# Sorted expert layer of a two-block kernel: 128-slot tiles replaced by pairs of 64-slot tiles, with the down product turned

## The chip, the cores and the metric

The kernel runs on one core of one Trainium2 chip. The metric is device microseconds of one execution; lower is better. The core has TensorE (PE), which multiplies and transposes into eight PSUM banks of 512 fp32 columns, and VectorE (DVE), ScalarE (ACT), GpSimd (POOL) and SyncE (SP), whose queue issues the DMA transfers. Each engine runs its own instruction list in order and waits for the others by semaphores. PE's clock is granted at one of two levels, 1.2 and 2.4 GHz; the profile gives it as 0.50 or 1.00, or a mean of these over a stretch.

## What is computed

Two batches of 512 tokens with 128 features go through four blocks. The last of them, the subject here, is a top-1 expert layer with 8 experts (128 to 512 to 128):

```python
logits = x_flat @ w_gate + b_gate
route_p = jnp.max(softmax(logits), -1); route_idx = jnp.argmax(probs, -1)
h = relu(einsum('nd,edm->enm', x_flat, W1) + b1[:, None, :])
y = einsum('enm,emd->end', h, W2) + b2[:, None, :]
out = y[route_idx, arange(n)] * route_p[:, None]      # gated and added to the residual
```

The blocks before it are a cross attention, a top-2 expert layer in which every expert sees every token, and an eight-head cross attention whose work is cut into four quarters (numbered 0 to 3, two for each batch). Every matrix product of large size is made of three fp16 products (high*high, high*low, low*high); one such triple is the helper `mm3`.

## The kernel before

For the last layer the tokens of a batch are sorted by expert into slots. Slots come in tiles, each tile belongs to one expert, and an expert's last tile may be partly empty. With tiles of 128 slots a batch of 512 tokens needs at most 4 + 8 - 1 = 11 tiles (`TS`); which expert a tile has is known only at run time. The stages are:

1. `gate`, `ranks`, `bases`, `positions`: DVE finds each token's expert, PE counts ranks by matmul, DVE makes each token's slot, the expert of each tile (`tile_expert_int`) and the rows that select its bias (`tile_is_expert`).
2. `onehots` and `gather`: for each group of tiles (`GROUPS`) and each 128 tokens k, a one-hot matrix (line 238, by DVE or POOL) and two matmuls (lines 844, 845) that bring the tokens to their slots, with `sorted_hi` on ACT and `sorted_lo` on DVE as the fp16 halves.
3. For every tile SP reads the expert's number and copies that expert's 512 KB of split weights inside SBUF into one of `NW` = 4 buffers (line 303).
4. `up1`: one bias matmul of 512 columns (line 860) and 4 chunks of `mm3` (lines 603 to 605) with the weights stationary and 128 slots as columns. ACT makes the relu (`hidden_hi`, line 574), DVE its low half (`hidden_lo`, line 1254).
5. `down1`: the hidden values are the stationary operand and the weights move (lines 875 to 878), so the result has the slots in partitions. ACT and DVE split it (`y1_hi`, `y1_lo`), and `give_back` multiplies it with a one-hot (`return_onehot`, line 1224) of 512 token columns (lines 888, 890), adding into the batch's bank.
6. `returned_T`, `turn_back`, `last_out`: the sum is copied, turned by PE, scaled and added to the residual, and stored.

PE's order in the loop over the 22 tiles is `up1(t + 1)`, a piece of `gather` where the table `GATHER` has one, `down1(t)`, `give_back(t - 1)`. Between them stand the last quarter of the attention (`turn1(3)` in tile 0, `mix1(3)` in tile 2) and what leads from it to the routing of batch 1: residual, statistics and normalisation (`stats(3, 1)` on DVE, `rstd` on POOL, `apply(3, 1)` on ACT), `transpose_z` in tile 4, `logits` in tile 5, `gate` in tile 6, `ranks` in tile 6, `bases` in 7, `positions` in 8, `onehots(4)` and `pos_diag` in 9. Where PE has nothing to do and the clock matters, `keep_busy` (line 610) issues matmuls that nobody reads; there is none in the loop over the tiles.

The helper for one-hots and the order of PE's loop, as they were:

```python
def on_pool(g, k):
    return k in ((), (), (2, 3), range(K))[g] if g < NG else g > NG
...
for t in range(TILES):
    if t + 1 < TILES:
        up1(t + 1)
    if t in GATHER:
        gather(*GATHER[t])
    down1(t)
    if t:
        give_back(t - 1)
```

## Time and profile before

| | us |
|---|---|
| median of 3 runs (range) | 166.48 (166.36 to 166.74) |
| the profiled execution | 166.47 |
| its span, first to last instruction | 164.7 |
| PE busy in the span | 139.6 (85%) |
| DVE busy | 117.4 (71%) |
| POOL busy | 84.9 (52%) |
| ACT busy | 82.1 (50%) |

The span is what the rows of the profile cover; 1.8 us lie around it. Busy time is a share over stages with different limits, so it is read by stage. A matmul's row gives its start and a modelled duration with the way through the array in it; in a train of matmuls the distance between starts is what each costs. Only four-pass fp32 matmuls and transposes are marked f32.

### The profile page before, as it was taken

To read this page: it belongs to the slowest core of one execution; us is meant where nothing else is said; L and a number is where in the kernel's file an instruction comes from. 1 tells how busy PE (TensorE), PEld (TensorE's weight loads), DVE (VectorE), ACT (ScalarE), POOL (GpSimd) and SP (SyncE) were. 2 spreads that over 40 slices of the span, in tenths; PEclk is the share of its full clock that TensorE was granted. 3 is DMA by queue.
4 is the path that set the end of the run, shared out by engine and by line. 5 is a ranking of instruction groups with operands and counts; after the bars stand their busy time and mean duration, and the time that the engine had idled before them with its cause. 6 is when DMAs were issued, how large, how long until landed. Compare 5 with 4: busy or idle time off the path is not lost.

```text
span 164.7 us, 3657 instructions
## 1 busy us (share of the span) xinstructions
PE 139.6 (85%) x1318; PEld 93.6 (57%) x1318; DVE 117.4 (71%) x390; ACT 82.1 (50%) x201; POOL 84.9 (52%) x84
## 2 busy tenths in 40 slices
PE   6689999967998875866795966699999899999991
PEld 2275866344674442733553625567788677778850
DVE  1688983999449935879377899769499876755542
ACT  3036369756796469353819006162944445344421
POOL 1644723946973566667749579602021999800000
PEclk9955559999999999999999699999999999999999
DMA  5999920000000000000000029433543663556301
GB/s 154 338 426 429 432 96 0 0 0 4 2 0 0 4 0 0 0 8 0 0 0 0 0 94 381 166 127 131 203 183 131 257 251 135 229 220 253 133 0 64
DMA packets 5057, 19.97 MB, mean 121 GB/s; under 512 B 560, under 2 KB 1200, under 8 KB 4528
## 3 DMA queue, kind: packets, MB, share of 16 engines
q1 hardware_dynamic: 5040, 19.75, 30.6%
q8 instruction: 10, 0.16, 0.4%
q14 instruction: 7, 0.06, 0.1%
HBM read 7.69 MB, written 0.52 MB: 50 GB/s over the span
## 4 chain that ended last, share of the span: by engine, by line
PE 39%; DVE 36%; ACT 13%; issue 4%; POOL 3%; DMA 2%; DVEq 0%; ACTq 0%; POOLq 0%
PE bank L610 6%; ACT expert_out L486 4%; PE bank L603 4%; ACT z L413 3%; PE bank L605 3%; PE bank L604 3%; DVE stats L948 3%; DVE hidden_lo L1102 3%; DVE hidden_lo L1254 3%; POOL rstd L329 3%; DVE w L238 2%; PE bank L664 2%; PE bank L888 2%; PE bank L860 2%; PE bank L626 2%
## 5 line engine op out<-in xcount | busy, mean ns | idle before, releaser
L610 PE MATMUL bank<-ones 128*128 128x512 f16 x105 | 30.1, 429 | 3.4 <-ACT expert_out L486 2.2
L238 POOL TENSOR_SCALAR w<-slot_row,pos 128x512 f16<-128x512 f16 (+1 forms) x18 | 26.3, 1478 | 9.0 <-DVE pos L1197 9.0
L363 POOL TENSOR_TENSOR x_res<-x_res,expert_out 128x512 f32<-128x512 f32 x16 | 20.8, 1298 | 14.0 <-ACT expert_out L486 13.0
L1254 DVE SCALAR_TENSOR_TENSOR hidden_lo<-bank,hidden_hi 128x512 f16<-128x512 f32 x22 | 15.1, 688 | 13.5 <-ACT hidden_hi L574 13.4
L574 ACT ACTIVATE hidden_hi<-bank 128x512 f16<-128x512 f32 x22 | 13.1, 596 | 21.4 <-PE bank L605 21.4
L341 POOL TENSOR_TENSOR w_split<-w,w_split 128x512 f16<-128x512 f32 x16 | 18.6, 1182 | 3.6 <-ACT w_split L424 3.6
L610 PEld LDWEIGHTS bank<-ones 128*128 128x128 f16 x105 | 10.6, 107 | 15.0 <-issue 6.2
L329 POOL TENSOR_TENSOR rstd<-var_eps,minus_half 128x4 f32<-128x4 f32 x8 | 8.2, 1020 | 20.9 <-DVE var_eps L957 17.0
L1102 DVE SCALAR_TENSOR_TENSOR hidden_lo<-bank,hidden_hi 128x512 f16<-128x512 f32 x16 | 11.0, 687 | 9.3 <-ACT hidden_hi L477 9.3
L875 PE MATMUL bank<-tile_weights,hidden_hi 128*128 128x128 f16 x88 | 15.9, 219 | 0.4 <-DVE hidden_lo L1254 0.3
L603 PE MATMUL bank<-w_hi,hidden_hi 128*128 128x128 f16 x64 | 11.5, 220 | 5.4 <-DVE hidden_lo L1102 5.4
L876 PE MATMUL bank<-tile_weights,hidden_lo 128*128 128x128 f16 x88 | 15.9, 219 | 0.0
L877 PE MATMUL bank<-tile_weights,hidden_hi 128*128 128x128 f16 x88 | 15.9, 219 | 0.0
L605 PE MATMUL bank<-sorted_hi,tile_weights 128*128 128x128 f16 x88 | 15.9, 219 | 0.0
L604 PE MATMUL bank<-sorted_lo,tile_weights 128*128 128x128 f16 x88 | 15.9, 219 | 0.0
L603 PE MATMUL bank<-sorted_hi,tile_weights 128*128 128x128 f16 x88 | 15.9, 219 | 0.0
L486 ACT ACTIVATE expert_out<-bank,expert_gate 128x128 f32<-128x128 f32 x44 | 12.7, 386 | 3.3 <-DVE expert_gate L1096 3.1
L413 ACT ACTIVATE z<-x_res,minus_mean_rstd,rstd 128x128 f32<-128x128 f32 x24 | 9.9, 481 | 7.9 <-POOL minus_mean_rstd L332 7.9
L603 PEld LDWEIGHTS bank<-w_hi,hidden_hi 128*128 128x128 f16 x64 | 6.2, 98 | 9.7 <-DVE hidden_lo L1102 9.1
L605 PE MATMUL bank<-w_hi,hidden_lo 128*128 128x128 f16 x64 | 11.5, 219 | 0.0
L604 PE MATMUL bank<-w_lo,hidden_hi 128*128 128x128 f16 x64 | 11.5, 219 | 0.0
L844 PE MATMUL bank<-w,z_hi 128*128 128x512 f16 (+2 forms) x32 | 9.4, 314 | 1.9 <-DVE w L238 1.9
(192 smaller groups left out, 398.9 us busy)
## 6 DMA issues: line engine op xcount, KB each, us to landing
tile_weights<-w_split SPq DMA_DIRECT2D x22, 512.0 KB, 3.2
w<-in_w_dram SPq DMA_DIRECT2D x2, 2048.0 KB, 15.1
w<-in_w_dram SPq DMA_DIRECT2D x1, 1024.0 KB, 7.5
attn_weights<-in_attn_dram SPq DMA_DIRECT2D x1, 1024.0 KB, 9.5
x_res<-in_x_dram SPq DMA_DIRECT2D x2, 256.0 KB, 4.1
early<-in_early_dram SPq DMA_DIRECT2D x1, 384.0 KB, 3.7
out_dram<-x_res SPq DMA_DIRECT2D x1, 256.0 KB, 3.4
out_dram<-x_res SPq DMA_DIRECT2D x2, 128.0 KB, 1.7
```

The lines of the kernel that those rows point to most:

```text
L238: return eng.tensor_scalar(G[:, t, a:b], iotas[:, a:b], pos[:, t:t + 1], None, ALU.is_equal)
L341: pool.tensor_tensor(w1_part(i, 1), w1f[:, i * F1:(i + 1) * F1], w1_part(i, 0), ALU.subtract).then_inc(s("w1_lo"), 1)
L363: pool.tensor_tensor(half(x, b), half(x, b), yg[:, u % 3, :].rearrange("p (k d) -> p k d", k=K), ALU.add).then_inc(s("x2"), 1)
L486: last = a.activation(yg[:, u % 3, k * D:(k + 1) * D], y0_bank[u % 3][:, k * D:(k + 1) * D], ACT.Copy, scale=gt[:, b * K + k, e:e + 1])
L603: mm(out_ap, sh, mh, start=start, stop=False, skip_group_check=True)
L604: mm(out_ap, sh, ml, start=False, stop=False, skip_group_check=True)
L605: return mm(out_ap, sl, mh, start=False, stop=stop, skip_group_check=True)
L610: mm(bank[at][:, :], ones16[:, :], ones16[:, :].unsqueeze(1).to_broadcast([P, 4, P]), start=True, stop=True, skip_group_check=True)
L875: mm(bank[y1_bank(t)][:, 0:D], hc, wh, start=c == 0, stop=False, skip_group_check=True)
L876: mm(bank[y1_bank(t)][:, 0:D], lc, wh, start=False, stop=False, skip_group_check=True)
L1102: v.scalar_tensor_tensor(hl[:, u % 3, :], h0_bank[u % 3][:, :], 0.0, hh[:, u % 3, :], ALU.max, ALU.subtract).then_inc(s("h_lo"), 1)
L1254: v.scalar_tensor_tensor(hl[:, t % 2, :], h1_bank[t % 2][:, :], 0.0, hh[:, t % 2, :], ALU.max, ALU.subtract).then_inc(s("h1_lo"), 1)
```

## The change

Tiles become 64 slots wide. A batch has 8 + 7 = 15 of them: the first tile of each expert stands at a fixed place (tile e belongs to expert e), and 7 more (`TO`) take what is over 64 tokens of an expert, at run time as before. Two tiles make a step, the eighth step of a batch has one, so there are 8 steps a batch (`TS`) and 16 in all. What follows from it:

- `up1` has one bias matmul for both tiles and, for each tile, 12 matmuls with 64 columns; `down1` has a bias matmul of 128 columns and, for each tile, 12 matmuls of 64 columns, with the weights now stationary and the hidden values moving. Its result has features in partitions, so ACT copies it (`yT_copy`) and PE turns it (`turn_sorted`, an fp32 transpose) before `y1_hi`, `y1_lo` and `give_back`, which runs a step later than before.
- The 8 fixed tiles read their weights from `w1_split` directly and their bias rows from a table made early (`sel0`). Only the 7 others of a batch are copied, 14 copies in place of 22, into 6 buffers in place of 4.
- Slots a batch go from 1408 to 960, the groups for `gather` from 128, 256, 512 and 512 slots to 128, 256, 384 and 192.
- The routing arithmetic has three more small DVE operations for each batch, and two are added early.
- The work between the tiles is put at other steps, `up1` of batch 1's first step is issued only after batch 0's last `down1`, and both first groups of batch 1 get their one-hots from DVE there.

```diff
-        TS = K + X - 1
-        S = TS * P
-        GROUPS = ((0, 1), (1, 3), (3, 7), (7, 11))
+        W = 64
+        TO = N // W - 1
+        TT = X + TO
+        S = TT * W
+        TS = X
+        GROUPS = ((0, 1), (1, 3), (3, 6), (6, 8))
-        NW = 4
+        NW = 6
-            return k in ((), (), (2, 3), range(K))[g] if g < NG else g > NG
+            return k in ((), (), (2, 3), range(K))[g] if g < NG else g > NG + 1
...
+            for i in range(B * TO):
+                b, j = i // TO, i % TO
+                if j == 0:
+                    sp.wait_ge(s("tile_expert"), b + 1)
+                e = nc.sync.value_load(texi[0:1, b * (TO + 1) + j:b * (TO + 1) + j + 1], min_val=0, max_val=X - 1)
+                if i >= NW:
+                    before = i - NW
+                    sp.wait_ge(s("yT_ps"), before // TO * TS + (X + before % TO) // 2 + 1)
+                sp.dma_start(wt[:, i % NW], w1s[:, bass.ds(e, 1)]).then_inc(s(f"weights_in{i % NW}"), 16)
...
+            def yT_copy(t):
+                act.wait_ge(s("yT_ps"), t + 1)
+                if t >= 2:
+                    act.wait_ge(s("y1_ps"), t - 1)
+                a.copy(yc[:, t % 2, :], yT_bank[:, 0:P]).then_inc(s("yT_copy"), 1)
...
+            def weights(t, i, layer, part, c):
+                if i < X:
+                    return w1s[:, i, layer, part, c * P:(c + 1) * P]
+                return wt[:, over_load(t, i) % NW, layer, part, c * P:(c + 1) * P]
...
+                for i in tiles(t):
+                    if i >= X:
+                        pe.wait_ge(s(f"weights_in{over_load(t, i) % NW}"), 16 * (over_load(t, i) // NW + 1))
+                    for c in range(M1):
+                        last = mm3(h[:, c, i % 2, :], weights(t, i, 0, 0, c), weights(t, i, 0, 1, c),
+                                   zsh[:, g % 2, o:o + W], zsl[:, g % 2, o:o + W], start=False)
...
+                for i in tiles(t):
+                    y = yT_bank[:, i % 2 * W:(i % 2 + 1) * W]
+                    for c in range(M1):
+                        wh, wl = (weights(t, i, 1, part, c) for part in range(2))
+                        o = c * P + i % 2 * W
+                        last = mm3(y, wh, wl, hh[:, t % 2, o:o + W], hl[:, t % 2, o:o + W], start=False, stop=c == M1 - 1)
+                last.then_inc(s("yT_ps"), 1)
+
+            def turn_sorted(t):
+                pe.wait_ge(s("yT_copy"), t + 1)
+                if t:
+                    pe.wait_ge(s("y1_lo"), t)
+                else:
+                    pe.wait_ge(s("shift1"), 4)
+                tr(y1_bank[:, 0:D], yc[:, t % 2, :], ident[:, :]).then_inc(s("y1_ps"), 1)
...
             for t in range(TILES):
-                if t + 1 < TILES:
+                if (t + 1) % TS:
                     up1(t + 1)
+                if t == 6:
+                    ranks(1)
                 if t in GATHER:
                     gather(*GATHER[t])
                 down1(t)
                 if t:
-                    give_back(t - 1)
+                    turn_sorted(t - 1)
+                if t > 1:
+                    give_back(t - 2)
                 if t == 0:
                     turn1(3)
-                if t == 2:
+                if t == 1:
                     mix1(3)
+                if t == 3:
+                    transpose_z(3, 1)
                 if t == 4:
-                    transpose_z(3, 1)
-                if t == 5:
                     logits(3, 1)
-                if t == 6:
-                    ranks(1)
-                if t == 9:
+                if t == TS - 1:
+                    gather(NG, 0, K)
+                    gather(NG + 1, 0, K)
                     pos_rows(1)
-                if t == TS + 1:
+                    up1(TS)
+                if t == TS + 2:
                     turn_back(0)
+            turn_sorted(TILES - 1)
+            give_back(TILES - 2)
             give_back(TILES - 1)
             turn_back(1)
```

On DVE and ACT the same work is put at earlier steps: `divide1(3)` at step 0, `probs1` at 1, `out1(3)` and `stats(3, 1)` at 2, `apply(3, 1)` at 3, the transposed copies at 4, `gate(1, 1)` at 5, `bases(1)` and `positions(1)` at 6, `onehots` and `pos_diag` at 7.

PE, one tile late in batch 1 before the change: the bias matmul, the first triple of `up1`, the first triple and the bias of `down1`, and `give_back` (bank1 is the batch's sum, `b12_hi_lo` the biases).

```order
L860 MATMUL bank6<-tile_is_expert,b12_hi_lo 128x512 [waits weights_in1]
L603 MATMUL bank6<-sorted_hi,tile_weights 128x128
L604 MATMUL bank6<-sorted_lo,tile_weights 128x128
L605 MATMUL bank6<-sorted_hi,tile_weights 128x128
...
L875 MATMUL bank7<-tile_weights,hidden_hi 128x128 [waits y1_lo,h1_lo]
L876 MATMUL bank7<-tile_weights,hidden_lo 128x128
L877 MATMUL bank7<-tile_weights,hidden_hi 128x128
...
L878 MATMUL bank7<-b12_hi_lo,tile_is_expert 128x128
L888 MATMUL bank1<-return_onehot,sorted_out 128x512 [waits y1_hi,return_onehot]
L890 MATMUL bank1<-return_onehot,sorted_out 128x512 [waits y1_lo]
```

PE, one step late in batch 1 after the change; left out are the other matmuls of the two tiles, which read the same.

```order
L897 MATMUL bank6<-tile_is_expert,b12_hi_lo 128x512
L627 MATMUL bank6<-sorted_hi,tile_weights 128x64 [waits weights_in3]
L628 MATMUL bank6<-sorted_lo,tile_weights 128x64
...
L627 MATMUL bank6<-sorted_hi,tile_weights 128x64 [waits weights_in4]
...
L913 MATMUL bank7<-tile_is_expert,b12_hi_lo 128x128 [waits yT_copy,h1_lo]
L627 MATMUL bank7<-hidden_hi,tile_weights 128x64
L628 MATMUL bank7<-hidden_lo,tile_weights 128x64
...
L930 MATMUL bank2<-early,sorted_out_T 128x128 [waits y1_lo,yT_copy]
L939 MATMUL bank1<-return_onehot,sorted_out 128x512 [waits y1_hi,return_onehot]
L941 MATMUL bank1<-return_onehot,sorted_out 128x512 [waits y1_lo]
```

A step has 48 matmuls of 64 columns where a tile had 24 of 128, the weights are the second operand (the stationary one) in both products, and a transpose stands ahead of the give-back.

DVE, from the last step before batch 1's one-hots to its first sorted group, before the change (x4 is four instructions that read alike):

```order
L1254 SCALAR_TENSOR_TENSOR hidden_lo<-bank,hidden_hi 128x512 [waits h1_hi,pos]
L1228 TENSOR_TENSOR sorted_out<-bank,sorted_out 128x128 [waits y1_hi]
L1224 TENSOR_SCALAR return_onehot<-pos_row,slot_col 128x512 [waits returned]
L238 TENSOR_SCALAR w<-slot_row,pos 128x128 x4
L1211 TENSOR_SCALAR pos_diag<-ident,pos 128x128 x4
L1254 SCALAR_TENSOR_TENSOR hidden_lo<-bank,hidden_hi 128x512 [waits h1_hi]
L1217 TENSOR_TENSOR sorted_lo<-bank,sorted_hi 128x128 [waits sorted_hi]
```

And after it (line 246 is the one-hot, 1273 the diagonal, 1279 `sorted_lo`, 1319 `hidden_lo`):

```order
L1319 SCALAR_TENSOR_TENSOR hidden_lo<-bank,hidden_hi 128x512 [waits h1_hi,pos]
L1290 TENSOR_TENSOR sorted_out<-bank,sorted_out 128x128 [waits y1_hi]
L1286 TENSOR_SCALAR return_onehot<-pos_row,slot_col 128x512 [waits returned]
L246 TENSOR_SCALAR w<-slot_row,pos 128x128 x4
L246 TENSOR_SCALAR w<-slot_row,pos 128x256 x4
L1273 TENSOR_SCALAR pos_diag<-ident,pos 128x128 x4
L1279 TENSOR_TENSOR sorted_lo<-bank,sorted_hi 128x128 [waits sorted_hi]
L1279 TENSOR_TENSOR sorted_lo<-bank,sorted_hi 128x256 [waits sorted_hi]
L1319 SCALAR_TENSOR_TENSOR hidden_lo<-bank,hidden_hi 128x512 [waits h1_hi]
```

The four wider one-hots, which POOL made before, stand on DVE ahead of the diagonal, and no step's `hidden_lo` stands between the diagonal and the sorted groups.

## Rows read from the trace of the kernel before

**Rows 1.** The page's first line: span and instructions.

```profile
span 164.7 us, 3657 instructions
```

**Rows 2.** Busy time by stretch: length, PE, PEld, DVE, ACT, POOL busy, PEclk, DMA.

```profile
104.00:108.00 4.00, 2.75 (x31) 2.15 (x32) 2.76 (x6) 1.17 (x3) 1.52 (x1) 1.00 0.33 131
152.00:156.00 4.00, 4.00 (x57) 3.20 (x55) 2.21 (x7) 1.69 (x4) 0.00 (x0) 1.00 0.40 154
```

**Rows 3.** Timeline of PE, one late tile: start, duration, instruction.

```profile
151.92 0.38 PE L860 MATMUL bank<-tile_is_expert,b_hi_lo 128*128 128x512 f16 x1
152.13 0.22 PE L603 MATMUL bank<-sorted_hi,tile_weights 128*128 128x128 f16 x1
...
153.53 0.38 PE L888 MATMUL bank<-return_onehot,sorted_out 128*128 128x512 f16 x1
...
153.96 0.38 PE L860 MATMUL bank<-tile_is_expert,b_hi_lo 128*128 128x512 f16 x1
```

**Rows 4.** PE's short matmuls: 8 columns (first, last), 32 columns, that stretch's clock.

```profile
120.46 0.17 PE L603 MATMUL bank<-router_hi,zT_hi 128*128 128x8 f16 x1
...
120.74 0.17 PE L605 MATMUL bank<-router_hi,zT_lo 128*128 128x8 f16 x1
...
13.41 0.19 PE L604 MATMUL bank<-kq_lo,zT_hi 128*128 128x32 f16 x1
...
13.68 0.19 PE L605 MATMUL bank<-kq_hi,zT_lo 128*128 128x32 f16 x1
...
12.00:14.00 2.00, 2.00 (x18) 1.43 (x18) 1.59 (x5) 0.82 (x3) 1.42 (x3) 0.50 1.03 432
```

**Rows 5.** Timeline of PE, four fp32 transposes and the next matmul.

```profile
117.67 0.60 PE L626 MATMUL bank<-early,z 128*128 128x128 f32 x4
118.11 0.38 PE L860 MATMUL bank<-tile_is_expert,b_hi_lo 128*128 128x512 f16 x1
```

**Rows 6.** Groups by line: count, busy us, mean ns, idle before them.

```profile
L574 ACT ACTIVATE hidden_hi<-bank 128x512 f16<-128x512 f32 x22 | 13.1, 596 | 21.4 <-PE bank L605 21.4
L1254 DVE SCALAR_TENSOR_TENSOR hidden_lo<-bank,hidden_hi 128x512 f16<-128x512 f32 x22 | 15.1, 688 | 13.5 <-ACT hidden_hi L574 13.4
```

**Rows 7.** Timelines of DVE, PE and ACT: from attention's last quarter to batch 1.

```profile
102.50 0.75 DVE L1224 TENSOR_SCALAR return_onehot<-pos_row,slot_col 128x512 f16<-128x512 f16 x1
...
105.25 0.66 PE L758 MATMUL bank<-early,probs 128*128 128x128 f32 x4 [1.25 <-DVE probs L1018]
...
112.06 0.42 DVE L1128 TENSOR_TENSOR x_res<-bank,x_res 128x256 f32<-128x256 f32 x1
...
115.51 0.49 ACT L413 ACTIVATE z<-x_res,minus_mean_rstd,rstd 128x128 f32<-128x128 f32 x1 [0.71 <-POOL minus_mean_rstd L332]
...
121.00 0.18 DVE L1064 TENSOR_TENSOR logits<-bank,late 128x32 f32<-128x32 f32 x1
...
127.99 1.01 DVE L238 TENSOR_SCALAR w<-slot_row,pos 128x128 f16<-128x128 f16 x4
...
130.72 0.38 PE L860 MATMUL bank<-tile_is_expert,b_hi_lo 128*128 128x512 f16 x1
```

**Rows 8.** Timeline of DVE: batch 0's one-hots, four of 128 and four of 256.

```profile
95.71 2.67 DVE L238 TENSOR_SCALAR w<-slot_row,pos 128x128 f16<-128x128 f16 x8
```

**Rows 9.** Busy time by stretch, as in rows 2, ahead of the sorted layer.

```profile
87.24:90.30 3.06, 1.27 (x8) 0.84 (x9) 2.10 (x4) 3.06 (x8) 3.06 (x3) 1.00 0.00 0
90.30:93.80 3.50, 3.50 (x34) 2.40 (x35) 3.08 (x19) 0.45 (x2) 2.68 (x3) 0.51 0.00 0
95.00:100.00 5.00, 3.00 (x24) 1.50 (x23) 4.97 (x21) 0.72 (x3) 4.25 (x3) 1.00 0.44 176
```

**Rows 10.** The weight copies of line 303: issue to landing.

```profile
DMA to landing us min/median/max: 2.9/3.2/5.1
```

**Rows 11.** Timeline of PE: the last give-back's second matmul.

```profile
160.08 0.39 PE L890 MATMUL bank<-return_onehot,sorted_out 128*128 128x512 f16 x1
```

**Rows 12.** Timeline of DVE: the instruction behind the early table work.

```profile
27.11 0.69 DVE L969 TENSOR_TENSOR zT_lo<-bank,zT_hi 128x512 f16<-128x512 f32 x1 [2.15 <-ACT zT_hi L406]
```

More of the change, by code:

```diff
@@ L216, in on_pool, with tiles @@
         def on_pool(g, k):
-            return k in ((), (), (2, 3), range(K))[g] if g < NG else g > NG
+            return k in ((), (), (2, 3), range(K))[g] if g < NG else g > NG + 1
         def slots(g):
-            return GROUPS[g % NG][0] * P, GROUPS[g % NG][1] * P
-        GATHER = {0: (2, 0, 2), 1: (2, 2, 4), 3: (3, 0, 2), 4: (3, 2, 4), 9: (4, 0, 4), 10: (5, 0, 4),
-                  11: (6, 0, 2), 12: (6, 2, 4), 14: (7, 0, 2), 15: (7, 2, 4)}
-        SORTED = {2: 2, 5: 3, 10: 4, 11: 5, 13: 6, 16: 7}
+            return GROUPS[g % NG][0] * P, min(GROUPS[g % NG][1] * P, S)
+        def tiles(t):
+            return range(2 * (t % TS), min(2 * (t % TS) + 2, TT))
+        GATHER = {0: (2, 0, 2), 1: (2, 2, 4), 2: (3, 0, 2), 3: (3, 2, 4),
+                  TS: (6, 0, 2), TS + 1: (6, 2, 4), TS + 2: (7, 0, 2), TS + 3: (7, 2, 4)}
+        SORTED = {2: 2, 4: 3, TS + 2: 6, TS + 4: 7}
         TILES = B * TS
@@ L256, in gated_blocks_kernel @@
         turned_bank = ((bank[0],), (bank[4], bank[5]))
-        def y1_bank(t):
-            return 2 if t >= TS and t % 2 else 7
+        yT_bank, y1_bank = bank[7], bank[2]
         def gather_bank(g):
@@ L271, in last_user, with over_load @@
             return next((j for j in range(i - 1, -1, -1) if which(j) == which(i)), None)
+        def over_load(t, i):
+            return t // TS * TO + i - X
         W1_EARLY = 7
@@ L296, in _ @@
             sp.wait_ge(s("w1_lo"), W1S)
[L297 to L306 removed]
+            for i in range(B * TO):
[7 more added lines that the diff above has]
+                sp.dma_start(wt[:, i % NW], w1s[:, bass.ds(e, 1)]).then_inc(s(f"weights_in{i % NW}"), 16)
+            sp.wait_ge(s("x4"), 1)
+            sp.dma_start(tok(out, 0), half(x, 0)).then_inc(s("stored"), 16)
             for part, (k0, k1) in enumerate(END_PARTS[1]):
@@ L559, in y1_hi @@
                     act.wait_ge(s("returned"), t - 1)
-                a.copy(yhl[:, t % 2, 0, :], bank[y1_bank(t)][:, 0:D]).then_inc(s("y1_hi"), 1)
+                a.copy(yhl[:, t % 2, 0, :], y1_bank[:, 0:D]).then_inc(s("y1_hi"), 1)
             def returned_T(b):
@@ L856, in up1 @@
                     pe.wait_ge(s("x3"), 3)
-                pe.wait_ge(s(f"weights_in{t % NW}"), 16 * (t // NW + 1))
                 if t % TS == GROUPS[g % NG][0]:
                     pe.wait_ge(s("sorted_lo"), g + 1)
-                mm(h1_bank[t % 2][:, :].rearrange("p (c n) -> p c n", c=M1), b12s[:, 0:P], bc(sel[:, t // TS, t % TS, :], [BR, M1, P]),
+                h = h1_bank[t % 2][:, :].rearrange("p (c i n) -> p c i n", c=M1, i=2)
+                mm(h, b12s[:, 0:P], selected(t).rearrange("p i c -> p c i").unsqueeze(3).to_broadcast([BR, M1, 2, W]),
                    start=True, stop=False, skip_group_check=True)
-                for c in range(M1):
-                    wh, wl = (wt[:, t % NW, 0, part, c * P:(c + 1) * P] for part in range(2))
-                    last = mm3(h1_bank[t % 2][:, c * P:(c + 1) * P], wh, wl, zsh[:, g % 2, o:o + P], zsl[:, g % 2, o:o + P], start=False)
+                for i in tiles(t):
+                    o = i * W - GROUPS[g % NG][0] * P
+                    if i >= X:
[3 more added lines that the diff above has]
+                                   zsh[:, g % 2, o:o + W], zsl[:, g % 2, o:o + W], start=False)
                 last.then_inc(s("h1_ps"), 1)
```

142 lines of the change are left out of this document (77 added, 65 removed).

## The prediction

> **What bounds the kernel now.** The first row gives what the sum is made against: a span of 164.7 us [rows 1], in an execution of 166.47 us, so 1.8 us lie around the span; the median of the three runs is 166.48, the same. Busy shares of the whole say little here, so I read the sorted layer stretch by stretch. Late in it, at 152 to 156, PE is busy all of the time and DVE little more than half [rows 2]: there PE's train of work is the bound. Early in it, at 104 to 108, neither is full [rows 2]: there a chain through DVE, ACT and PE sets the pace, from the last quarter of the attention to the routing of batch 1 [rows 7]. So the layer has two parts, to be costed apart. Part one runs until batch 1's first `up1` starts at 130.72 [rows 7]. Part two runs from there to the second matmul of the last `give_back` at 160.08 [rows 11], 29.36 us. What follows 160.08 (copy, turn, residual, store) is left alone by the change and moves with it.
>
> **PE's price of a step.** A late tile takes 153.96 - 151.92 = 2.04 us [rows 3]: 0.21 for the bias, 0.43 for the two give-back matmuls, and from 152.13 to 153.53 1.40 for 25 matmuls of 128 columns, 0.056 each. What a matmul with 64 columns and a weight load of its own costs, no row shows. It cannot be more than the 0.056 of 128 columns, nor less than the 8-column matmuls of the router, each also with its load: 0.28 us for 11, 0.0255 each [rows 4]. The nearest row is the 32-column one at half clock: 0.27 for 10, 0.027 each, clock 0.50 in that stretch [rows 4]; 32 columns at 1.2 GHz stream as long as 64 at 2.4. So I take 0.028. The Trainium skill, "TensorE: Matmul & The Clock Gate", section "LDWEIGHTS (loading the stationary operand)", says that a load takes its column count over 1.2 GHz, 107 ns for 128 columns; by that rule a step's 48 loads alone would be 5.1 us and the change a heavy loss. This case's trace disagrees with it already at 0.056 and 0.0255 a pair.
>
> A full step is then 0.21 + 24 x 0.028 = 0.88 for `up1`, 0.056 + 0.67 = 0.73 for `down1`, 0.43 for give-back, and one fp32 transpose: four take 118.11 - 117.67 = 0.44 [rows 5], so 0.11, with 0.15 (a fourth of 0.60) as upper bound. Together 2.15 us for two tiles. A step with one tile is 0.55 + 0.39 + 0.54 = 1.48. The relu (0.60) and its low half (0.69) [rows 6] lie between a step's `up1` and its `down1`; PE meanwhile has the previous `down1`, turn and give-back and the next `up1`, about 2.1 us, so they stay hidden. Only where that cover is thin, behind the last step, do the added copy and turn show. A gather matmul of 512 columns costs what the bias does, about 0.215; 384 columns 0.16, 192 columns 0.08.
>
> **Part one: the chain to batch 1.** The routing arithmetic gains three small operations, 0.18 each alone as the one at 121.00 [rows 7], about half of it overlapped; I take 0.35 a batch (0.1 to 0.5). The two early ones fall into DVE's idle 2.15 us before 27.11 [rows 12]: nothing, and 0.3 us if they did not. So batch 0's first steps begin 0.3 later. The division of attention's last quarter no longer stands behind a return one-hot of 0.75 at 102.50 [rows 7], so its transposes start at 105.25 + 0.3 - 0.75 = 104.8. From there PE has transposes 0.5, `up1(2)` 0.88, gather 0.65, `down1(1)` 0.73, a turn 0.11, `mix1(3)` 0.67: end 108.4. Before, another tile and a wait for its sorted group stood in between. DVE still has a low half and a sorted group then, so the residual comes at 108.95, not 112.06: 3.1 earlier. From it to `apply` on ACT the same operations take the same 3.45 (112.06 to 115.51): 112.4. From `apply` to the gate was 5.5 (115.51 to 121.00); PE's train and ACT's copies meet one step less but wait for the same z, and I count 5.6: 118.0. From gate to one-hots was 7.0 (121.00 to 127.99) with three steps' DVE work in between (about 1.05 each, 0.69 of it the low half [rows 6]), now two: 7.0 - 1.05 + 0.35 = 6.3, one-hots at 124.35. Then DVE makes eight, not four, before the diagonal: 2.6 [rows 8] plus 0.9 for the diagonal, 127.85; the position rows on PE and the first sorted group, 0.35: `up1` of batch 1 at 128.2. That is 130.72 - 128.2 = **2.5 us earlier**. The chain could give back all of 3.65 if the new one-hots hid, or nothing if every handover cost 0.2 more.
>
> What PE itself saves in this part is lost in these waits, and so is what POOL and the weight copies save, since neither is late here.
>
> **Part two.** PE's work from 128.2: seven `up1` of 0.88 and one of 0.55, seven `down1` of 0.73 and one of 0.39, nine turns of 0.11 and ten give-backs of 0.43 (two left over from batch 0, and half of the last falls behind the end point), gathers 8 x (0.16 + 0.08) = 1.9, batch 0's turning back 0.44: 19.6. Waits: 0.15 for the third sorted group, and about 1.1 behind the last `down1`, where copy, turn, two splits and two give-backs follow each other with nothing to cover them. So 20.85 against 29.36.
>
> One load is late. The seventh weight copy of batch 1 takes the buffer that the fifth step frees. It is issued after that step's `down1` and lands 2.9 to 3.2 later [rows 10]. PE wants it after turn and give-back (0.54), the next step's four parts (2.15) and a bias (0.21), less 0.2 for the result's way to SP: 2.7 later. A wait of 0.45 (0.2 to 0.6), in which PE has nothing else. Part two is then 21.3, **8.05 us shorter**.
>
> Without the clock the sum is -2.5 - 8.05 = -10.55, so 155.9.
>
> **The clock.** The gate ends at 118.0 + 1.6; the low half behind it and batch 0's last full `down1` with turn and give-back (0.6 + 0.73 + 0.54) end at 121.5. Between that and 128.2 PE has only a one-tile `down1`, a turn, a give-back, 16 gather matmuls and the position rows, 2.4 of 6.7 us, since it waits for DVE; no `keep_busy` stands there. The trace has one such stretch: PE was busy 1.27 of 3.06 us and the clock then fell, to 0.51 over the next 3.5 us [rows 9]; with 3.00 of 5.00 it stayed at 1.00 [rows 9]. I expect it to fall here. That earlier fall lost 3.5 x 0.49 = 1.7 us of matmul time; here part of it falls into PE's waits, so 1.2 (0 to 1.7). **Forecast: 157.1 us**, faster by 9.4.
>
> **The rivals.**
> 1. The clock holds. For it: the 16 gather matmuls come spread out, which may be enough. 155.9.
> 2. Part one gives nothing: batch 1 starts no earlier than 130.72, because DVE's one-hots and diagonal, now in one piece, run against POOL and each handover costs more. For it: 4 extra one-hots of 256. 157.1 + 2.5 = 159.6.
> 3. A 64-column matmul costs as much as one of 128, because loading or feeding instructions binds it. In part two 360 of them (15 tiles of 24) cost 0.028 more, 10.1 us; in part one as many, half of it in waits, 5 us: 157.1 + 15.1 = 172, slower than before. It decides from about 0.046 a matmul on, where the 9.4 are used up. Against it: the 8-column rows at 0.0255 [rows 4]; for it, that no row shows 48 such pairs in one train. The load rule cited above would put it at still more.
> 4. Better: the clock holds, part one gives 3.65 and the loads are in time: 154.2.
>
> **How the numbers follow.** Forecast 0.45, clock holds 0.25, part one gives nothing 0.13, 64 columns as dear as 128 0.07, better 0.10. The likeliest one's own range, with 0 to 1.7 for the clock, 0.6 either way on the chain, and up to 0.6 for the turns (16 x 0.04), is 155.3 to 158.6. The range 153.9 to 160.0 takes in all but rival 3 and some of the worst of rival 2. Two measurements of this kernel can be told apart from 0.2% on, 0.3 us. Only rival 3 or several of the others' worst ends are slower: 0.08; no change 0.01; faster 0.91.
>
> **What would show it.** In the changed kernel's timeline: 64-column matmuls starting 0.028 apart (0.056 shows rival 3); a late full step of 2.15 between bias matmuls; the residual near 109, the gate near 118, batch 1's one-hots near 124.4 and its first bias matmul near 128 (130.7 shows rival 2); PEclk at 0.5 for some 2 to 3 us around 125 to 131 (1.00 shows rival 1); PE waiting for a weight copy once, in the last step of batch 1. Wrong altogether would be a wait that I have not counted inside the steady steps, where the transpose puts ACT and DVE twice into a step's loop.

## The result, and the profile after

The changed kernel takes 155.41 us (median of 4 runs, 154.65 to 156.27); the kernel before, beside it on the same chip, 166.61 (166.36 to 167.57). The ratio is 0.932, with a 95% interval of 0.925 to 0.939: faster by 11.2 us. The profiled execution took 156.27 us, its span is 154.5, so 1.8 us lie around it, as before. All rows below are of that execution, and my sum stood for 157.1.

The page's first line, for [rows 1]; then busy time by stretch, with the columns of [rows 2]: the two stretches that answer to those, and the five microseconds around the start of batch 1, for the clock of [rows 9].

```profile
span 154.5 us, 3977 instructions
```

```profile
104.00:108.00 4.00, 3.59 (x73) 3.12 (x71) 3.17 (x7) 2.36 (x6) 0.00 (x0) 1.00 0.76 299
...
123.00:124.00 1.00, 0.73 (x14) 0.73 (x15) 1.00 (x4) 0.00 (x0) 1.00 (x2) 0.71 0.00 0
124.00:125.00 1.00, 1.00 (x5) 0.40 (x4) 1.00 (x5) 0.00 (x0) 1.00 (x1) 0.50 0.66 266
125.00:126.00 1.00, 1.00 (x10) 0.99 (x9) 1.00 (x5) 0.00 (x0) 1.00 (x2) 0.50 1.04 418
126.00:127.00 1.00, 1.00 (x8) 0.72 (x7) 1.00 (x5) 0.27 (x1) 1.00 (x2) 0.58 0.95 377
127.00:128.00 1.00, 0.75 (x9) 0.43 (x7) 0.76 (x4) 0.37 (x1) 1.00 (x2) 1.00 1.02 410
140.00:144.00 4.00, 4.00 (x95) 3.27 (x94) 2.26 (x7) 1.64 (x6) 0.00 (x0) 1.00 0.13 49
```

PE is still busy all of the time late in the layer, but with 95 matmuls in 4 us where it had 57. Around the start of batch 1 its clock falls to 0.50, the lower of its two levels (1.2 GHz), while DVE is busy without a pause.

The timeline of PE, one late full step (two tiles of 64 slots), for [rows 3]:

```profile
140.46 0.38 PE L897 MATMUL bank<-tile_is_expert,b_hi_lo 128*128 128x512 f16 x1
140.68 0.19 PE L627 MATMUL bank<-sorted_hi,tile_weights 128*128 128x64 f16 x1
...
141.38 0.22 PE L913 MATMUL bank<-tile_is_expert,b_hi_lo 128*128 128x128 f16 x1
...
142.13 0.31 PE L930 MATMUL bank<-early,sorted_out_T 128*128 128x128 f32 x1
142.28 0.38 PE L939 MATMUL bank<-return_onehot,sorted_out 128*128 128x512 f16 x1
...
142.71 0.38 PE L897 MATMUL bank<-tile_is_expert,b_hi_lo 128*128 128x512 f16 x1
```

From 140.68 to 141.38 stand 24 matmuls of 64 columns: 0.70 / 24 = 0.029 each. The step takes 142.71 - 140.46 = 2.25 us: `up1` 0.92, `down1` 0.75, the turn 0.15, give-back 0.43. One tile of 128 slots took 2.04 before [rows 3], and a batch had eleven of them; now it has seven full steps and one with a single tile.

The timelines of DVE and PE along the chain to batch 1 and at the end, for [rows 7, 8, 11]; a bracket is idle time and what ended it:

```profile
108.42 0.42 DVE L1188 TENSOR_TENSOR x_res<-bank,x_res 128x256 f32<-128x256 f32 x1
...
117.14 0.18 DVE L1124 TENSOR_TENSOR logits<-bank,late 128x32 f32<-128x32 f32 x1
...
123.84 2.54 DVE L246 TENSOR_SCALAR w<-slot_row,pos 128x128 f16<-128x128 f16 x8
126.04 1.54 DVE L1273 TENSOR_SCALAR pos_diag<-ident,pos 128x128 f16<-128x128 f16 x4
...
127.63 0.40 PE L852 MATMUL bank<-pos_diag,ones 128*128 128x128 f16 x4 [0.25 <-DVE pos_diag L1273]
127.87 0.38 PE L897 MATMUL bank<-row_of_expert,b_hi_lo 128*128 128x512 f16 x1
...
149.89 0.39 PE L941 MATMUL bank<-return_onehot,sorted_out 128*128 128x512 f16 x1
```

Batch 1's first bias matmul stands at 127.87, before at 130.72: 2.85 earlier. From there to the last give-back it is 22.02 us, before 29.36: 7.34 shorter. What follows is 154.5 - 149.89 = 4.61 (before 4.62). So the whole difference of the two profiled executions, 10.2 us, lies in the two parts of the prediction.

The weight loads of the copied tiles (durations in ns: lowest, median, highest), then who waited for the copies and their landing times, for [rows 10]:

```profile
L627 PEld LDWEIGHTS bank<-sorted_hi,tile_weights x56: 96/98/98, 110.7 to 145.7; 128*128 128x128 f16 x56
...
  PEld bank L627: 1.3, 2
  PE bank L627: 0.2, 1
...
DMA to landing us min/median/max: 2.9/4.3/5.2
```

### The profile page after: what moved, and what is told of

It reads as the page before. It is cut to its first block, busy times and chain, and to the rows that moved or that the text cites. A ratio compares the mean times of both kernels' runs of the same rounds, so it can differ in the third digit from the quotient of the medians.

```text
span 154.5 us, 3977 instructions
## 1 busy us (share of the span) xinstructions
PE 123.8 (80%) x1502; PEld 82.2 (53%) x1502; DVE 111.4 (72%) x382; ACT 78.7 (51%) x205; POOL 72.0 (47%) x80
## 4 chain that ended last, share of the span: by engine, by line
DVE 46%; PE 21%; ACT 14%; DMA 6%; issue 6%; POOL 5%; DVEq 0%; ACTq 0%; SPq 0%; POOLq 0%
ACT z L424 5%; DVE stats L1006 4%; DMA tile_weights<-w_split 4%; ACT expert_out L497 4%; POOL rstd L340 3%; PE bank L627 3%; DVE w L246 3%; PE bank L634 3%; DVE hidden_lo L1162 3%; PE bank L629 3%; PE bank L628 3%; DVE mean_var L1009 2%; DVE z L1022 2%; DVE hidden_lo L1319 2%; DVE scores_shifted L1068 2%
## 5 line engine op out<-in xcount | busy, mean ns | idle before, releaser
L634 PE MATMUL bank<-ones 128*128 128x512 f16 x105 | 28.9, 416 | 3.5 <-ACT expert_out L497 2.2
L1319 DVE SCALAR_TENSOR_TENSOR hidden_lo<-bank,hidden_hi 128x512 f16<-128x512 f32 x16 | 11.0, 687 | 9.4 <-ACT hidden_hi L594 9.3
L1162 DVE SCALAR_TENSOR_TENSOR hidden_lo<-bank,hidden_hi 128x512 f16<-128x512 f32 x16 | 11.0, 687 | 9.3 <-ACT hidden_hi L488 9.3
L246 POOL TENSOR_SCALAR w<-slot_row,pos 128x192 f16<-128x192 f16 (+1 forms) x14 | 13.7, 993 | 8.7 <-DVE pos L1259 8.7
L594 ACT ACTIVATE hidden_hi<-bank 128x512 f16<-128x512 f32 x16 | 9.6, 600 | 12.6 <-PE bank L629 12.6
L650 PE MATMUL bank<-early,z 128*128 128x128 f32 x32 | 5.6, 302 | 5.8 <-ACT z L424 3.4
L488 ACT ACTIVATE hidden_hi<-bank 128x512 f16<-128x512 f32 x16 | 9.8, 613 | 0.1
L435 ACT CAST w_split<-w 128x512 f16<-128x512 f32 x16 | 9.6, 623 | 0.0
L868 PE MATMUL bank<-w,z_hi 128*128 128x128 f16 (+3 forms) x32 | 8.3, 290 | 1.2 <-DVE w L246 1.1
L650 PEld LDWEIGHTS bank<-early,z 128*128 128x128 f32 x32 | 3.8, 150 | 8.8 <-ACT z L424 5.3
L561 ACT CAST sorted_hi<-bank 128x128 f16<-128x128 f32 (+3 forms) x8 | 2.8, 356 | 10.8 <-PE bank L869 10.7
L417 ACT CAST zT_hi<-bank 128x512 f16<-128x512 f32 x8 | 4.7, 592 | 7.0 <-PE bank L650 7.0
```

The lines of the kernel that those rows point to most:

```text
L246: return eng.tensor_scalar(G[:, t, a:b], iotas[:, a:b], pos[:, t:t + 1], None, ALU.is_equal)
L634: mm(bank[at][:, :], ones16[:, :], ones16[:, :].unsqueeze(1).to_broadcast([P, 4, P]), start=True, stop=True, skip_group_check=True)
L1162: v.scalar_tensor_tensor(hl[:, u % 3, :], h0_bank[u % 3][:, :], 0.0, hh[:, u % 3, :], ALU.max, ALU.subtract).then_inc(s("h_lo"), 1)
L1319: v.scalar_tensor_tensor(hl[:, t % 2, :], h1_bank[t % 2][:, :], 0.0, hh[:, t % 2, :], ALU.max, ALU.subtract).then_inc(s("h1_lo"), 1)
```

## The experiments

In the table, "one-hots" is the start of DVE's eight one-hots of batch 1, the next two columns say how far behind it the first and the second bias matmul of batch 1 start, part two is the time from the first of these to the last give-back's second matmul, and the clock is the lowest PEclk of a whole microsecond from 121 to 130, all from the run's own profile. Ratios are to the kernel before on the same chip.

| kernel | one-hots | first, second bias | part two | clock | median us | ratio, 95% |
|---|---|---|---|---|---|---|
| the change | 123.84 | 4.03, 4.94 | 22.02 | 0.50 | 155.41 | .932 (.925-.939) |
| 1 the change again | 123.09 | 4.19, 5.28 | 22.19 | 0.50 | 156.01 | .937 (.934-.941) |
| 2 seven buffers | 124.05 | 4.02, 4.93 | 21.73 | 1.00 | 155.31 | .934 (.929-.938) |
| 3 busy boundary | 123.67 | 4.02, 4.93 | 22.02 | 1.00 | 156.02 | .937 (.933-.941) |
| 4 diagonal later | 123.16 | 3.25, 4.75 | 24.66 | 0.50 | 157.66 | .949 (.945-.954) |
| 5 diagonal between | 122.89 | 3.25, 4.86 | 22.70 | 0.50 | 155.41 | .934 (.926-.942) |
| 6 between, seven, busy | 122.02 | 2.83, 3.97 | 21.94 | 1.00 | 154.50 | .929 (.922-.935) |
| 7 not turned | 125.85 | 4.02, 4.94 | 24.07 | 1.00 | 160.96 | .969 (.961-.977) |
| 8 half columns | 124.34 | 4.19, 5.30 | 21.39 | 0.50 | 154.83 | .929 (.922-.936) |
| 9 all copied | 124.38 | 4.02, 4.93 | 27.04 | 1.00 | 161.75 | .969 (.960-.979) |
| 10 GpSimd later | 123.23 | 2.72, 3.64 | 22.21 | 1.00 | 154.62 | .925 (.915-.935) |
| 11 all four | 122.90 | 2.41, 3.55 | 22.15 | 1.00 | 153.74 | .920 (.912-.928) |
| 12 between, busy | 123.65 | 2.83, 3.97 | 22.22 | 1.00 | 154.78 | .924 (.917-.932) |

One-hots of kernels that differ ahead of them by no more than a weight buffer or matmuls that nobody reads stand up to 2 us apart between executions (122.02 to 124.05 in runs 1 to 6), so places are compared behind them, within one trace. The clock differs between executions too: without matmuls added for it, it fell at this place in five (the change, runs 1, 4, 5 and 8) and stayed at 1.00 in four (runs 2, 7, 9 and 10).

**1. The change once more.**

> The changed kernel itself, run beside the next three. Both theories: 154.6 to 156.3 us, as in its first four runs; the spread is the clock's, so the mean granted clock and the span of the single runs should go together (0.98 with about 153 us of span, 0.92 to 0.96 with about 154.3).

156.01 us. Between the runs, mean clock and span do not go together: the highest mean clock, 0.986, belongs to a span of 154.7 us and 0.978 to one of 153.2. The mean clock alone says little of the time.

**2. One weight buffer more.**

```diff
-        NW = 6
+        NW = 7
```

> Seven weight buffers in place of six, so that the last copy of batch 1 no longer waits for a buffer that is freed late. My theory: PE's wait in the last step of batch 1 (0.28 us in the trace) goes, 0.3 us faster than the changed kernel. Rival: the wait is the copy's own way through a busy queue; then 0 and the wait stays.

The view of PE's waits has no row with a DMA any more, and part two is 21.73 us, 0.3 to 0.5 shorter than in the two profiled executions of the change. So the waits for copies were real and are worth that much; the difference of the medians to run 1, 0.7 us, is not resolved by the intervals.

**3. The clock held at the boundary.**

```diff
+                if t == TS - 1:
+                    keep_busy(3, 7)
                 down1(t)
...
                     gather(NG, 0, K)
+                    keep_busy(3, 2)
                     gather(NG + 1, 0, K)
```

> Nine matmuls that nobody reads are put into PE's wait between the batches (seven ahead of the one-tile down product, two between the two gathers), so that the clock should stay at 1.00 there. The theory of the prediction (the fall costs 1.2): 0.8 to 1.2 us faster than the changed kernel, first bias matmul of batch 1 as much earlier. Rival, from the trace: the fall lies in time in which PE waits for DVE's one-hots and diagonal, and costs nothing: 0 to 0.2, first bias matmul of batch 1 at the same distance from the one-hots (4.0 us).

Busy time by stretch of this run, and its timeline of PE:

```profile
124.00:125.00 1.00, 0.78 (x8) 0.35 (x6) 1.00 (x6) 0.00 (x0) 1.00 (x2) 1.00 0.84 340
125.00:126.00 1.00, 0.98 (x8) 0.71 (x9) 1.00 (x5) 0.27 (x1) 1.00 (x1) 1.00 1.02 410
```

```profile
127.45 0.40 PE L852 MATMUL bank<-pos_diag,ones 128*128 128x128 f16 x4 [0.80 <-DVE pos_diag L1276]
127.69 0.38 PE L897 MATMUL bank<-row_of_expert,b_hi_lo 128*128 128x512 f16 x1
```

The clock stays at 1.00, the gathers end earlier, and PE then waits 0.80 us for DVE's diagonal in place of 0.25. The bias matmul stands 4.02 behind the one-hots, as in the change, and the time is that of run 1. Run 2 says the same without an edit at this place: its clock too stayed at 1.00, and its two bias matmuls stand 4.02 and 4.93 behind the one-hots, against 4.03 and 4.94 in the change. So in the profiled execution of the change the fall costs nothing, because DVE ends last either way.

It costs something where it comes later. Busy time by stretch of run 1, the same kernel:

```profile
127.00:128.00 1.00, 1.00 (x17) 0.76 (x17) 0.41 (x1) 0.00 (x0) 1.00 (x2) 0.68 0.83 332
```

There the position rows and the first `up1`, which nothing covers, run partly at half clock: the bias matmuls stand 4.19 and 5.28 behind, so the second is 0.35 later than in run 3. Nor does run 3 alone show that its nine matmuls held the clock, since run 2 held it without them; it stayed at 1.00 in all four executions that have them (runs 3, 6, 11 and 12).

**4. The diagonal a step later.**

```diff
                     onehots(NG + 1)
+                if t == TS:
                     pos_diag(1)
...
-                    pos_rows(1)
                     up1(TS)
+                if t == TS:
+                    pos_rows(1)
```

> The diagonal of batch 1 on DVE and the position rows on PE go one step later, behind the first sorted groups and the first step. My theory (DVE's chain sets when batch 1 starts): its first bias matmul comes 0.9 to 1.2 us earlier behind the one-hots, and the time is 0.8 to 1.2 us below the changed kernel's. Rival (PE at half clock sets it, its gathers being late): 0 to 0.3.

The bias matmul came 0.8 to 0.9 earlier, at the low end of the 0.9 to 1.2 expected, and the whole became 1.6 us slower. The timelines of ACT and PE:

```profile
130.83 0.39 PE L852 MATMUL bank<-pos_diag,ones 128*128 128x128 f16 x4
...
131.25 0.58 ACT L565 CAST pos_row<-bank 128x512 f16<-128x512 f32 x1 [2.22 <-PE bank L852]
131.74 0.60 ACT L594 ACTIVATE hidden_hi<-bank 128x512 f16<-128x512 f32 x1
...
136.04 0.39 PE L897 MATMUL bank<-row_of_expert,b_hi_lo 128*128 128x512 f16 x1 [1.41 <-DVE sorted_lo L1280]
```

ACT works in order. Its copy of the position row still stood in the first step, waited 2.22 us for matmuls that now came late, and the next step's relu waited behind it; the third `up1` then waited for a sorted group. I had moved the producer of that row to a later place and left its consumer where it stood in ACT's list.

**5. The diagonal between the two sorted groups.**

```diff
                     gather(NG + 1, 0, K)
+                    up1(TS)
                     pos_rows(1)
-                    up1(TS)
...
                     sorted_lo(NG)
+                    pos_diag(1)
                     sorted_lo(NG + 1)
...
                     onehots(NG + 1)
-                    pos_diag(1)
```

> The move of the diagonal once more, now without the late wait: on VectorE it stands between the two first differences of batch 1 (where VectorE idled 1.35 us when the diagonal was moved a step later), on TensorE its matmuls stand right behind the first up product of batch 1, and ScalarE is as in the change. My theory: the first up product needs the first difference alone, so its bias matmul comes about 3.2 us behind the one-hots (4.2 in the unchanged kernel), and no wait is moved ahead of ScalarE's work of the next step; of the 1.0 us about 0.4 goes to the diagonal's matmuls, which now stand in the step; time 155.2 to 155.7, ratio .933 to .936. Rival: the second difference, now behind the diagonal, sets the end and the second step starts no earlier: 156.0, ratio .937, as the change itself.

The first bias matmul came 3.25 behind the one-hots, as expected, and no late wait came up. But the second stood 4.86 behind, nearly where the change has it: PE's `up1` and gathers now came last, at half clock. 155.41 us is inside the expected 155.2 to 155.7, but the interval of the ratio also holds run 1.

**6 and 12. The same with the clock held**, in run 6 with seven buffers as well. The edits are those of runs 2, 3 and 5.

> The diagonal between, with seven weight buffers and with the nine matmuls without use at the batch boundary, the version that the runs so far point to. Theory: the gains stand in different places (0.9 of start of batch 1, some 0.3 of waits for copies, and the first up product at full clock, 0.2 to 0.4 us shorter) and add up: 154.0 to 154.8, ratio .925 to .930. Rival: what is gained at the boundary is lost behind it, since the next step waits for VectorE's second difference: 155.3, as with seven buffers alone.

> The diagonal between the two differences and the nine matmuls without use, but six weight buffers: apart from those matmuls the kernel of the fifth run. It asks what the fall of the clock costs once VectorE's diagonal no longer covers it. Theory: in the fifth run the second up product of batch 1 starts 4.86 us behind the one-hots with the clock at 0.50 for most of three microseconds; here the clock stays at 1.00 and that becomes 3.9 to 4.1, and the time falls by as much, 154.5 to 154.9, ratio .927 to .931. Rival: the shorter boundary of the sixth run came from its seventh buffer or from that execution alone: 4.8 again and 155.2 to 155.6.

Busy time by stretch, first of run 5, where the next microsecond has 0.50 too, then of run 12, where the clock is 1.00 throughout; then the two bias matmuls of run 12:

```profile
124.00:125.00 1.00, 1.00 (x9) 0.58 (x7) 1.00 (x5) 0.27 (x1) 1.00 (x2) 0.50 0.99 397
125.00:126.00 1.00, 1.00 (x7) 0.69 (x6) 1.00 (x5) 0.00 (x0) 1.00 (x2) 0.50 1.00 397
```

```profile
125.00:126.00 1.00, 1.00 (x9) 0.72 (x10) 1.00 (x5) 0.27 (x1) 1.00 (x1) 1.00 1.01 406
```

```profile
126.48 0.38 PE L897 MATMUL bank<-row_of_expert,b_hi_lo 128*128 128x512 f16 x1
127.62 0.38 PE L897 MATMUL bank<-row_of_expert,b_hi_lo 128*128 128x512 f16 x1
```

Between the kernels of runs 5 and 12 only the nine matmuls differ, and in their profiles the clock. The second bias matmul moves from 4.86 to 3.97 behind the one-hots: 0.89 us for the clock in these two executions, once the diagonal no longer covers it. Run 6 has the same 3.97, so the buffers have no part in it; run 12's median of 154.78 lies in its expected range. The whole times don't settle it: the intervals of the two ratios overlap.

**7. The down product not turned.**

```diff
-    y = yT_bank[:, i % 2 * W:(i % 2 + 1) * W]
+    y = y1_bank(t)[i % 2 * W:(i % 2 + 1) * W, 0:D]
...
-    last = mm3(y, wh, wl, hh[...], hl[...], ...)
+    last = mm3(y, hh[...], hl[...], wh, wl, ...)
...
-    turn_sorted(t - 1)
```

ACT's copy for the turn goes too, and give-back stands one step behind the down product, as before the change.

> The down product as it was before the change: the hidden tile of 64 slots is the stationary operand and the weights move with 128 columns, so nothing is turned and ScalarE copies nothing for it; tiles of 64, fixed first tiles and everything else stay. My theory: a matmul's price goes with its moving columns, so a full step's down product costs 24 x 0.055 + 0.1 = 1.4 us in place of 0.75 and 0.15 for the turn, 0.5 more in a full step where TensorE is never idle: part two 4 us longer, part one 2 to 4, 161 to 164 in all, ratio .967 to .985. Rival: the steps wait for VectorE and ScalarE anyway, and the turn with its copy costs what it saves: within 1 us of the change.

160.96 us, just under the 161 to 164 that I expected, 5 us over the change. The timeline of PE, one late step:

```profile
144.28 0.38 PE L888 MATMUL bank<-tile_is_expert,b_hi_lo 128*128 128x512 f16 x1
145.29 0.24 PE L907 MATMUL bank<-b_hi_lo,tile_is_expert 128*64 128x128 f16 x2
...
146.61 0.39 PE L924 MATMUL bank<-return_onehot,sorted_out 128*128 128x512 f16 x1
...
147.05 0.38 PE L888 MATMUL bank<-tile_is_expert,b_hi_lo 128*128 128x512 f16 x1
```

The step is 2.77 us, 0.52 more than 2.25. The down product takes 146.61 - 145.29 = 1.32 in place of 0.90 with its turn. Part two grows by 2.05 only: up to the last bias matmul it is 2.86 longer (19.95 us against 17.09), and from there to its end 0.81 shorter (4.12 against 4.93), where no copy and turn follow the last product. Batch 1's one-hots come 2.0 later.

**8. Half the columns.** This kernel leaves out the upper 32 slots of every tile.

```diff
-    zsh[:, g % 2, o:o + W], zsl[:, g % 2, o:o + W]
+    zsh[:, g % 2, o:o + W // 2], zsl[:, g % 2, o:o + W // 2]
```

and the same in the outputs and in the down product.

> Leaves out the upper 32 slots of each tile in the up and down products: 32 moving columns in place of 64, same number of matmuls. It asks how far the price of a matmul still goes with its columns. By the row of the 8-column matmuls (0.0255 apart) against 0.029 for 64 columns, a full step of 48 becomes 0.17 us shorter, part two 1.2 and the whole 1.5 to 2: 154 to 154.5. Rival: the price is that of the columns, 0.0145 each: 0.7 a step, 5 us or more off part two, 149 or less.

The timeline of PE, one late step up to its turn:

```profile
140.81 0.38 PE L897 MATMUL bank<-tile_is_expert,b_hi_lo 128*128 128x512 f16 x1
141.03 0.18 PE L627 MATMUL bank<-sorted_hi,tile_weights 128*128 128x32 f16 x1
...
141.63 0.22 PE L913 MATMUL bank<-tile_is_expert,b_hi_lo 128*128 128x128 f16 x1
...
142.29 0.31 PE L930 MATMUL bank<-early,sorted_out_T 128*128 128x128 f32 x1
```

24 matmuls take 141.63 - 141.03 = 0.60, 0.025 each: half the columns take 14% off, not half. The step's saving is 0.10 + 0.09 = 0.19 us, near the 0.17 expected; of the 1.2 expected in part two 0.6 arrived against the change and 0.8 against run 1, whose clock also came back late. At 64 columns, smaller tiles have next to nothing left to give PE.

**9. The fixed tiles copied too.**

```diff
-    if i < X:
-        return w1s[:, i, layer, part, c * P:(c + 1) * P]
     return wt[:, over_load(t, i) % NW, layer, part, c * P:(c + 1) * P]
...
+    sp.dma_start(wt[:, i % NW], w1s[:, bass.ds(e, 1)] if j >= 0 else w1s[:, j + X:j + X + 1])...
```

> What the fixed first tiles are worth by themselves: here the first eight tiles of each batch get their weights by copies too, as the late ones do (30 copies in place of 14, six buffers as in the change, two tiles of 64 a step). Theory: a step uses up two copies, and the nearest rows put one at about 1.3 us of transfer, so a pair takes 2.6 us where TensorE needs 2.25: each full step waits 0.3 or more for weights, some 2 to 4 us over both batches, 158 to 160, ratio .948 to .96. Rival: three steps of lead hide the copies, and the fixed tiles save no time: within 0.5 us of the change.

161.75 us, worse than the theory's 158 to 160. The timeline of PE, matmuls that waited for a copy in batch 1:

```profile
139.24 0.20 PE L628 MATMUL bank<-sorted_hi,tile_weights 128*128 128x64 f16 x1 [0.17 <-DMA tile_weights<-w_split]
140.51 0.20 PE L628 MATMUL bank<-sorted_hi,tile_weights 128*128 128x64 f16 x1 [0.75 <-DMA tile_weights<-w_split]
...
146.25 0.20 PE L628 MATMUL bank<-sorted_hi,tile_weights 128*128 128x64 f16 x1 [1.09 <-DMA tile_weights<-w_split]
147.52 0.23 PE L628 MATMUL bank<-sorted_hi,tile_weights 128*128 128x64 f16 x1 [0.74 <-DMA tile_weights<-w_split]
```

Where PE waits for both tiles of a step, it gets them 1.27 us apart, so a pair costs 2.54, more than a step of 2.25. PE's view of its waits puts 4.3 us on seven of them over both batches. Keeping the first eight tiles' weights where they are is worth about half of the change's gain; without it the kernel is still faster than before (0.969).

**10. GpSimd's one-hots behind VectorE's.**

```diff
                 pool.wait_ge(s("pos"), b + 1)
+                if b:
+                    pool.wait_ge(s("onehot"), onehots_made(False, NG + 1, K - 1))
```

> The change with one wait more: GpSimd starts its eight one-hots of batch 1 only after VectorE's eight of that batch, not beside them. In the change a one-hot of 128 columns takes VectorE 0.31 us there and a diagonal 0.38, in a stretch in which GpSimd works on the same tile; the diagonal takes 0.18 to 0.2 where GpSimd rests. Theory: the two engines slow each other, so VectorE's eight one-hots take 1.2 to 1.6 us in place of 2.54, and the first up product of batch 1 starts 0.8 to 1.2 earlier; GpSimd's own end 1.5 to 2 later, and TensorE's third gather of batch 1 asks for the first of them 3 us later than now they come, so nothing waits: 154.6 to 155.2, ratio .929 to .932. Rival: the durations are VectorE's own, nothing is gained, and GpSimd's later one-hots cost: 156 to 157.

DVE's one-hots at the start of batch 1, first of the change, then of this run: by shape (count, busy us, mean ns, idle), and all eight (lowest, median and highest ns, first and last start); then this run's timelines of DVE, POOL and PE:

```profile
L246 DVE TENSOR_SCALAR w<-slot_row,pos 128x256 f16<-128x256 f16 x4 | 1.6, 451 | 0.0
...
L246 DVE TENSOR_SCALAR w<-slot_row,pos 128x128 f16<-128x128 f16 x4 | 1.3, 383 | 0.0
...
L246 DVE TENSOR_SCALAR w<-slot_row,pos x8: 241/434/600, 123.8 to 125.8; 128x128 f16<-128x128 f16 x4, 128x256 f16<-128x256 f16 x4
```

```profile
L246 DVE TENSOR_SCALAR w<-slot_row,pos 128x256 f16<-128x256 f16 x4 | 0.9, 268 | 0.0
L246 DVE TENSOR_SCALAR w<-slot_row,pos 128x128 f16<-128x128 f16 x4 | 0.7, 236 | 0.0
...
L246 DVE TENSOR_SCALAR w<-slot_row,pos x8: 236/252/269, 123.2 to 124.5; 128x128 f16<-128x128 f16 x4, 128x256 f16<-128x256 f16 x4
```

```profile
123.23 1.50 DVE L246 TENSOR_SCALAR w<-slot_row,pos 128x128 f16<-128x128 f16 x8
124.90 8.04 POOL L246 TENSOR_SCALAR w<-slot_row,pos 128x384 f16<-128x384 f16 x8 [8.53 <-DVE w L246]
...
125.95 0.38 PE L899 MATMUL bank<-row_of_expert,b_hi_lo 128*128 128x512 f16 x1
```

The eight one-hots take 1.50 us in place of 2.54, and the first bias matmul stands 2.72 behind their start, not 4.03. Part two is 22.21 us, 0.2 longer than the change's: TensorE's gathers come as far behind the first bias matmul as in the change, so GpSimd's later one-hots are in time, but a later bias matmul waits 0.29 for VectorE's third sorted group, where it waited 0.10. The theory holds for the 1.3 us; 154.62 is at the low end of the range expected.

**11. All four edits.**

> All four small edits in one: the diagonal between the two differences, seven weight buffers, the matmuls without use at the batch boundary, and GpSimd's one-hots behind VectorE's. Theory: with VectorE no longer slowed the boundary becomes 0.8 to 1.2 us shorter than in the run with the first three: 153.2 to 153.7, ratio .92 to .924. Rival: behind the one-hots the gathers on TensorE (eight of 128 and eight of 256 columns) become what the first up product waits for, and most of it is lost: 154.2 or more.

153.74 us, 0.920 of the kernel before (0.912 to 0.928): 0.04 us outside the expected range, and the fastest version here. Its interval lies below that of run 1 and overlaps a little with that of the first measurement of the change. From the one-hots to the second bias matmul it needs 3.55 us, against 3.64 in run 10 and 3.97 in run 12: the edits overlap, since each shortens what the others wait for.

## Why the prediction came out as it did

The forecast was 157.1 us and the range 153.9 to 160.0; it came out at 155.41. Against the profiled execution of 156.27 the sum was 0.83 too high, and its terms account for that: 1.2 for the clock, which cost nothing there, and 0.35 more gained in part one, less 0.71 not gained in part two. That these errors even out in part is luck. The other 0.86 is spread, since the profiled execution is the slowest of the four: they lie 1.6 us apart, so the 0.3 us from which I thought two measurements could be told apart is too little. Three small sums are off: 118.0 + 6.3 is 124.3, not 124.35; rival 4 comes to 154.3, not 154.2; the likeliest range ends at 155.9 + 1.7 + 0.6 + 0.6 = 158.8, not 158.6.

- **64 columns (rival 3).** Taken as 0.028, measured 0.029. The rows of 32 columns at half clock and of 8 columns [rows 4] were the right ones to lean on; run 8 shows the bottom at 0.025. A load's own row lasts 0.098 (the median), and the pairs still start 0.029 apart, so the loads overlap. Adding 48 of them up, as the prediction does once, counts time that is not spent. For 64 and 128 columns the Trainium skill, "TensorE: Matmul & The Clock Gate", section "Back-to-back issue gap", has a formula of columns over 2.4 plus 2.5 ns, 29 and 56 ns, which this case's 0.029 and 0.056 agree with, though it calls it the gap of a single matmul. For a train with loads it gives about 81 ns at 128 columns; that the 0.056 here does not bear out.
- **The step, and part two.** 2.15 taken, 2.25 measured: `up1` 0.92 for 0.88, `down1` 0.75 for 0.73, the turn 0.15 for 0.11 (my upper bound), give-back as taken. A tenth over seven full steps of batch 1 is 0.7, and part two was shortened by 0.71 less than the 8.05 of the sum; so what the late copy took less than I had was used up by other small terms, among them two more turns at 0.15. The relu and its low half stayed hidden in the steady steps, as I had said.
- **The late copy.** I had 0.45 for the seventh copy of batch 1, and PE waited 0.28: from the bias matmul at 144.96 PE's next matmul of that step comes at 145.45, where a bias takes 0.21. In batch 0 there is one more such wait of 0.18, which I had not counted. Run 2 takes both away.
- **Part one (rival 2).** 2.5 taken, 2.85 measured. The residual came at 108.42 (taken 108.95), the gate at 117.14 (118.0), the one-hots at 123.84 (124.35), the bias matmul at 127.87 (128.2). The first stretch gave more than taken; from the gate to the one-hots it took 6.70, not 6.35, and from the one-hots 4.03, not 3.85. The places themselves move between executions: batch 0's one-hots stand at 96.38 here, 0.67 later than before, where I had 0.35, and between 95.44 and 96.88 in runs 1 to 5. Counted from them, the bias matmul came 31.49 behind in place of 35.01, a gain of 3.52 where my sum has 2.85. Rival 2's mechanism, VectorE running against GpSimd, is there: run 10 puts it at 1.3 us, 0.77 in the one-hots and 0.53 in the diagonal. For the one-hots it was already inside my price, because [rows 8], from which I took 2.6, were made beside a busy GpSimd too (4.25 of 5.00 in [rows 9]); from their start to the diagonal's it took 2.20. For the diagonal it was not: 0.9 taken, 1.59 from its start to the position rows.
- **The clock (rival 1).** That it would fall was right for the profiled execution: 0.50 from 124 to 126. It was luck in part, since four profiles without matmuls added there show no fall. That this costs 1.2 was the step that failed. I let only part of the lost matmul time fall into PE's waits; DVE's diagonal ends behind PE's last gather even at half clock, so in that execution all of it lies in a wait (runs 2 and 3), and in run 1, where the fall came later, all but 0.35. With that cover gone it costs 0.89 (runs 5 and 12). So the time is near rival 1's 155.9, but by another way: the clock did not hold.
- **What each part of the change is worth.** Without the turn it would be 5 us slower (run 7), without the fixed first tiles 5.7 (run 9), each against run 1 on another chip; by the ratios to the kernel before on the same chip both are 0.032, 5.3 us. I had counted both inside other terms; each alone would have eaten about half of the gain. No run puts the work between the tiles back to its old places, so how much of part one comes from the new places and how much from the shorter steps stays open.

## What to carry to other kernels

Price a matmul train from the shortest matmuls that the trace shows, and stop cutting tiles where the price no longer follows the columns: here 128 to 64 columns took 0.056 to 0.029, 64 to 32 only 0.029 to 0.025. A fall of the clock was a cost here only where TensorE ended last; find out who ends last in that stretch before charging it, and expect the charge to appear when another edit removes the cover. When a producer moves to a later place, move its consumer on every in-order engine as well, as the late diagonal showed by losing 1.6 us through a copy left standing on ScalarE.
